# Attention normalisation: the broadcast of 1/l as two bf16 halves, and the causal mask on VectorE

**Profile.** How to read it: one execution, slowest core, us unless ns; L and a number is a source line. 1 busy time by engine, 2 the same in 40 slices (tenths; PEclk the granted TensorE clock), 3 DMA queues, 4 the chain that set the end, 5 groups by cost and what they waited for, 6 DMA issues and landing times.

```text
span 3557.1 us, 32513 instructions; the slowest of 8 cores (3528.6 to 3557.1 us)
## 1 busy us (share of the span) xinstructions
PE 2783.7 (78%) x10566; PEld 968.4 (27%) x10566; DVE 871.6 (25%) x1175; ACT 1071.3 (30%) x1914; POOL 325.8 (9%) x686
## 2 busy tenths in 40 slices
PE   1577734888888888990999877888788888887798
PEld 0233311222222223430444333333222222221343
DVE  0011101434343442332000000000244434343243
ACT  0000002555555552230111111111355555554121
POOL 1000001111111110001000000010211111112100
PEclk8788866888888899995999988999888888888899
DMA  9533357000000008998777667787400000001754
GB/s 149 113 73 73 71 112 119 23 24 23 23 24 23 24 12 168 233 240 122 167 161 181 156 149 146 173 180 190 79 18 24 23 24 23 23 24 23 179 187 145
DMA packets 516114, 348.70 MB, mean 98 GB/s; under 512 B 347760, under 2 KB 497264, under 8 KB 507760
## 3 DMA queue, kind: packets, MB, share of 16 engines
q10 hardware_dynamic: 174336, 167.78, 16.3%
q1 hardware_dynamic: 248672, 119.05, 13.9%
q0 software_dynamic: 92944, 59.79, 13.3%
HBM read 287.33 MB, written 75.50 MB: 102 GB/s over the span
## 4 chain that ended last, share of the span: by engine, by line
PE 65%; DMA 21%; DVE 4%; issue 4%; ACT 3%; POOL 2%; SPq 0%; DVEq 0%; ACTq 0%; POOLq 0%
PE proj_ps L853 10%; PE proj_ps L301 8%; DMA vtok<-vstage 8%; PE c1op_ps L619 6%; PE c2op_ps L619 6%; PE a1l_ps L529 5%; PE a2l_ps L529 5%; PE a1c_ps L532 5%; PE a2c_ps L532 5%; PE a1s_ps L503 3%; PE a2s_ps L503 3%; DMA x2t_win<-x2t_spill 3%; PE a2bc_ps L413 2%; PE a1bc_ps L413 2%; DMA wqT<-wqrows 2%
## 5 line engine op out<-in xcount | busy, mean ns | idle before, releaser
L853 PE MATMUL proj_ps<-x2t_win,wagrp 128*128 128x512 bf16 x3072 | 710.8, 395 | 200.3 <-issue 87.9
L512 ACT ACTIVATE a1ptile<-a1s_ps,a1mbias 128x512 bf16<-128x512 f32 (+3 forms) x640 | 386.3, 623 | 376.3 <-PE a1s_ps L503 370.8
L512 ACT ACTIVATE a2ptile<-a2s_ps,a2mbias 128x512 bf16<-128x512 f32 (+3 forms) x640 | 386.8, 623 | 298.6 <-PE a2s_ps L503 293.3
L853 PEld LDWEIGHTS proj_ps<-x2t_win,wagrp 128*128 128x128 bf16 x3072 | 308.5, 101 | 602.6 <-issue 273.1
L301 PE MATMUL proj_ps<-xT,wqT 128*128 128x512 bf16 x1152 | 293.5, 422 | 158.6 <-DMA wqT<-wqrows 99.3
L529 PE MATMUL a1l_ps<-a1ptile,ones_c 128*1 128x512 bf16 (+3 forms) x640 | 237.3, 371 | 157.8 <-POOL a1ptile L518 109.9
L529 PE MATMUL a2l_ps<-a2ptile,ones_c 128*1 128x512 bf16 (+3 forms) x640 | 236.1, 369 | 81.8 <-POOL a2ptile L518 34.0
L405 DVE RECIPROCAL a1recl<-a1l_ps 1x512 f32<-1x512 f32 x64 | 213.8, 3341 | 137.2 <-PE a1c_ps L532 137.2
L405 DVE RECIPROCAL a2recl<-a2l_ps 1x512 f32<-1x512 f32 x64 | 213.8, 3340 | 136.1 <-PE a2c_ps L532 136.1
L532 PE MATMUL a1c_ps<-a1ptile,vtok 128*128 128x512 bf16 (+3 forms) x640 | 245.3, 383 | 0.0
L532 PE MATMUL a2c_ps<-a2ptile,vtok 128*128 128x512 bf16 (+3 forms) x640 | 243.3, 380 | 0.0
(11 more groups left out here) (134 smaller groups left out, 1748.1 us busy)
## 6 DMA issues: line engine op xcount, KB each, us to landing
x2t_win<-x2t_spill ACTq DMA_DIRECT2D x48, 2048.0 KB, 10.2
qf_spill<-qstage SPq DMA_DIRECT2D x128, 128.0 KB, 1.9
c1x_win<-x ACTq DMA_DIRECT2D x16, 1024.0 KB, 11.4
x_spill<-c1y_rows SPq DMA_DIRECT2D x16, 1024.0 KB, 11.0
c2x_win<-x_spill ACTq DMA_DIRECT2D x16, 1024.0 KB, 11.3
out<-c2y_rows SPq DMA_DIRECT2D x16, 1024.0 KB, 9.5
wagrp<-wa POOLq DMA_DIRECT2D x32, 480.0 KB, 18.0
wqrows<-wqkv POOLq DMA_DIRECT2D x18, 512.0 KB, 5.3
```

Source lines behind the costliest of these rows:

```text
L512: s.activation(ptile[sb_i][:, 0:n], sp[:, (q0 - w * 512):(q0 - w * 512) + n], AF.Exp, bias=mbias[:, hb:hb + 1])),
L853: last = t.matmul(pst[:, :], wg[:, c * (GF * 128) + g_in * 128: c * (GF * 128) + (g_in + 1) * 128], x2t_win[wbx][:, c * SW2:(c + 1) * SW2] ...
```

**Old kernel.**

| what | value |
|---|---|
| time, median of 2 runs | 3605.05 us (3584.37 to 3625.72) |
| profiled execution: its own time | 3558.64 us |
| profiled execution: span of the slowest core | 3557.1 us (cores 3528.6 to 3557.1) |
| TensorE matmul busy | 2783.7 us, 78% of the span |
| ScalarE busy | 1071.3 us, 30% |
| VectorE busy | 871.6 us, 25% |
| GpSimd busy | 325.8 us, 9% |
| exponentials L512, attention 1 and 2 | 386.3 and 386.8 us |
| reciprocals L405, attention 1 and 2 | 213.8 and 213.8 us, 64 each |
| masks L518, attention 1 and 2 | 108.1 and 108.2 us, 256 each, 425 and 428 ns |
| mean granted TensorE clock, core 5 | 0.866 |

**Task.**

```python
scores = jnp.einsum('bqhd,bkd->bhqk', q, k) * scale
scores = jnp.where(causal[None, None], scores, min_val)
attn = jax.nn.softmax(scores, axis=-1)
ctx = jnp.einsum('bhqk,bkd->bqhd', attn, v)
...
x = _layernorm(x + _L0_attn_ref(x, ...), axis=-1)
x = _layernorm(x + _L0_ffn_ref(x, ...), axis=-1)
```

**Patch.** The reciprocal row is split into a bf16 high part and a bf16 remainder, which are broadcast by two bf16 matmuls that accumulate in one bank instead of one float32 matmul. The split takes three ScalarE copies and one GpSimd subtraction. The causal masks go from GpSimd to VectorE, and in window 0 the reciprocal is emitted at step 3 instead of step 0.

```diff
@@ emit_recip
             tok_recip_bank[wb] = P.do(
                 "vector", (lambda v, lp=lp: v.reciprocal(recl[:, :], lp[0:1, :])),
                 waits=[tok_lpv_last, tok_bcast_copy], inc="ve")
-            ent[5] = tok_recip_bank[wb]
+            t1 = P.do("scalar", (lambda s: s.copy(recl_hb[:, :], recl[:, :])),
+                      waits=[tok_recip_bank[wb]], inc="ac")
+            t2 = P.do("scalar", (lambda s: s.copy(recl_hf[:, :], recl_hb[:, :])),
+                      waits=[t1], inc="ac")
+            t3 = P.do("gpsimd", (lambda g: g.tensor_sub(
+                recl_lf[:, :], recl[:, :], recl_hf[:, :])), waits=[t2], inc="gp")
+            t4 = P.do("scalar", (lambda s: s.copy(recl_lb[:, :], recl_lf[:, :])),
+                      waits=[t3], inc="ac")
+            ent[5] = [t1, t4]
@@ flush_norm
-                tok_bcmm = P.do("tensor", (lambda t: t.matmul(
-                    bc_ps[:, :], ones_rf[0:1, 0:128], recl[:, :], start=True, stop=True)),
+                tok_b1 = P.do("tensor", (lambda t: t.matmul(
+                    bc_ps[:, :], ones_r512[0:1, 0:128], recl_hb[:, :],
+                    start=True, stop=False)),
                     waits=[tok_recip, tok_bcast_copy,
                            st.tok_mbias[0], st.tok_mbias[1]], inc="mm")
+                tok_bcmm = P.do("tensor", (lambda t: t.matmul(
+                    bc_ps[:, :], ones_r512[0:1, 0:128], recl_lb[:, :],
+                    start=False, stop=True)),
+                    waits=[tok_b1], inc="mm")
@@ causal mask
                             tok_exp_bank[sb_i] = P.do(
-                                "gpsimd", (lambda g, sb_i=sb_i: g.tensor_mul(
+                                "vector", (lambda v, sb_i=sb_i: v.tensor_mul(
                                     ptile[sb_i][:, 0:128], ptile[sb_i][:, 0:128], mask01[:, :])),
-                                waits=[tok_exp_bank[sb_i]], inc="gp")
+                                waits=[tok_exp_bank[sb_i]], inc="ve")
@@ in the loop over steps
-                    if cc == (2 if w == 1 else 0) \
+                    if cc == (3 if w == 0 else 2 if w == 1 else 0) \
                             and len(pending_norm) == 1 and pending_norm[-1][5] is None:
                         emit_recip()
```

More of the change, by code:

```diff
@@ L376, in attn_block @@
         recl = sbT(f"{tag}recl", [1, 512], F32)
+        recl_hb = sbT(f"{tag}recl_hb", [1, 512], BF16)
+        recl_hf = sbT(f"{tag}recl_hf", [1, 512], F32)
+        recl_lf = sbT(f"{tag}recl_lf", [1, 512], F32)
+        recl_lb = sbT(f"{tag}recl_lb", [1, 512], BF16)
         bcast_sb = sbT(f"{tag}bcast_sb", [128, 512], F32)
```

**Predicted.** In attention TensorE was taken as near its limit, with ScalarE's in-order exponentials barely keeping pace. Stalls 20, broadcast -2, masks -1 and clock 7 make 24 us a head, 768 for 32 heads; 3605 + 768 = 4373, predicted 4370, range 4120 to 4540.

**Outcome.** New time over old: 1.2134, so slower.

| | before | after |
|---|---|---|
| time, median | 3582.9 us (10 runs, lowest 3551.16) | 4351.36 us (11 runs, lowest 4319.96) |
| ratio after to before | | 1.2134, 95% interval 1.2085 to 1.2183 |
| span of the slowest core, profiled execution | 3557.1 us | 4316.6 us |
| granted clock by core | 0.866 to 0.872 | 0.793 to 0.801 |

The change makes the kernel 768 us slower by the medians (4351.36 less 3582.9). Some executions have the cores of one die at a lower granted clock and take some per cent longer; ratios here are from executions without this, and where a kernel had few of them its lowest time is given beside the median.

What follows compares the result with a forecast made beforehand.

Steps and rivals of the forecast that it cites:

- stalls behind the reciprocal and the split, less the masks' waits: Attention stages: ScalarE standing still costs 20 us a head over four windows; 1 us of GpSimd mask waits comes off.
- low clock behind the new stalls: Windows 2 and 3: each new 5 us stall brings a 1.2 GHz stretch on TensorE, 3.5 us each, 7 a head.
- cheaper broadcast: Two bf16 matmuls with a wait between replace a float32 broadcast of two 0.75 us matmuls, saving 2 us a head.
- The mechanism: Attention stages: the first split copy, queued before the next exponentials, makes ScalarE stand still during the 3.34 us reciprocal.
- The length of a stall: One normalisation from the reciprocal's start: reciprocal, three ScalarE copies, GpSimd subtraction and hand-overs, 6.5 us.
- The masks: TensorE's 144 us of waits for GpSimd's masks, mostly inside the new stalls, so credited with only 1 us a head.

**Why the prediction was right.**

The forecast was 4370 us with a range of 4120 to 4540, and 4351 was measured. The main cause is that the split's copies stand in ScalarE's queue behind the reciprocal, ahead of the exponentials that TensorE needs: TensorE waited 552 us for exponentials where it had waited 19. With the split alone, the masks and the place of the reciprocal as before, the kernel took 4360 us. With the same four operations on VectorE it took 3644 us at the lowest, and with the same copies on ScalarE but emitted some steps later 3800 us at the lowest, 3841 in the median. The loss lies in where they stand, much more than in their work.

A head has four windows of queries and so four reciprocals and splits; at the end of window 0 a short chain of dependent operations finds the next head's maximum. The terms, each with what the two traces show, over both attention stages (32 heads) of the slowest core:

| term of the forecast | forecast, us | measured, us |
|---|---|---|
| stalls behind the reciprocal and the split, less the masks' waits | 19 x 32 = 608 | 642 |
| low clock behind the new stalls | 7 x 32 = 224 | 178 |
| cheaper broadcast | -2 x 32 = -64 | -35 |
| sum | 768 | 785 |
| what both stages grew by | | 775 |

The mechanism was right. That the sum came within 10 us of the measured one is partly luck: the stalls were 34 us more than forecast, the clock 46 less, the broadcast's gain 29 less, and these errors offset each other. The measured terms add up to 10 us more than the stages grew by, since the busy times of matmuls overlap: a group of three at the lower level is busy 0.67 us longer, but takes 0.64 us longer.

**The stalls.** TensorE's wait for exponentials rose from 19.4 to 552.1 us and the one for the first step of the maximum's chain from 9.8 to 212.3. The 143.9 us of waits for GpSimd's masks went, 40.4 came for masks on VectorE, 26.2 in place of 7.2 for the broadcast's input, and 8.9 less fell on the context's multiplication: together 533 + 203 - 144 + 40 + 19 - 9 = 642. The length of a stall was forecast as 3.3 for the reciprocal, 1.8 for copies, 1.0 for the subtraction and 0.4 for hand-overs, 6.5 us; it is 3.34, 1.86, 1.25 and the rest hand-overs, and ScalarE was away from exponentials for 7.0 us. For windows 0 to 3 of a head the forecast was 6.3, 2.7, 5.5 and 5.5 us; TensorE's new waits for the chain and for exponentials, as the mean of heads, are 7.3, 3.1, 5.9 and 5.6.

That it is the waiting was tested by itself: a copy of one element behind each reciprocal, 0.19 us of work, in the old kernel, made it 335 us slower. The other candidate, the masks queueing behind a long reciprocal on VectorE and the later place of window 0's reciprocal, is refuted: with these alone four cores at the old kernel's granted clock took 3520 to 3547 us, where the old kernel's eight had 3529 to 3557.

The reason why nothing overtakes is that ScalarE runs its queue in order. The trace shows it: the scores for the next exponentials were there, and three exponentials ran back to back, in 1.82 us, as soon as the last copy was out. The Trainium skill says the same in PSUM — Partial Sum Buffer, section Engine vs sequencer instructions: "ScalarE/VectorE/GpSimdE queues are strict FIFO." The trace agrees: no exponential ran in the 7.0 us.

**The clock.** Matmuls of scores, sums and contexts, the same number and shape, were busy 1418.6 us before and 1597.0 after, 178 us more. Behind TensorE's 64 waits of 5 us or more for exponentials a 512-column matmul takes 0.58 us for 3 to 8 us, in the median 4.4, and 0.38 later. As the mean of heads the busy time of these matmuls rose by 2.3 us in window 2 and 2.4 in window 3, not by the 3.5 forecast for each; another 1.1 us fell in window 1, for which the forecast had nothing. With useless matmuls in the stalls the granted clock rose from 0.80 to 0.87 and some 80 to 105 us came back. In the Trainium skill, TensorE: Matmul & The Clock Gate, section What's actually happening, the clock is gated by how busy the engine has been, with 1.2 GHz when idle and 2.4 GHz when busy. This trace agrees: 0.58 and 0.38 us are the two levels, and the filled stall of window 3 ended at the higher one.

**The broadcast.** From its start to the next matmul the broadcast with two bf16 matmuls takes 0.84 us at the higher clock, where the float32 one took 1.05, and 1.26 where it took 2.00 at the lower. Three of a head's four ran at the higher level before: 3 x 0.21 + 0.74 = 1.4 us a head, 44 us in all, if that had stayed. It did not: 44 of 126 ran at the lower level after, 28 before, so the gain is 35 us, against 64 forecast.

**The masks.** I gave them too much. Of the 143.9 us that TensorE waited for GpSimd's masks, 82.7 were one wait at the start of attention 1. There the first mask stood in GpSimd's queue behind its issues of output-weight loads, the last at 581.5 us. With the masks gone from GpSimd one wait of 71.6 us took its place: the first subtraction stood behind the same issues; and with neither on GpSimd a wait of 57 us came instead (last section). Only some 61 us were the masks' own, and VectorE's masks still cost 40. It was a small term, so the sum held.

**Where the work is put.** The split on VectorE, in the same queue as the reciprocal, still leaves the kernel some 80 to 90 us slower than the old one: TensorE waits 3.8 us longer for the next head's maximum in each head, and that is more than the broadcast gives back. What is left open is how the 335 us of the bare wait and the added work of 1.86 us of copies and 1.25 us of subtraction divide the rest of the loss among them; the clock enters into each, and the version with late copies kept a wait of 141 us at the broadcast, so it is no clean measure of the work. There TensorE waited only 10 us more for exponentials than in the old kernel, so the copies' own time in ScalarE's queue is a small part.

**What to carry to other kernels.**

Before an operation is given to an engine, ask what stands behind it in that engine's queue, and when its input will be there; a free share of 70% is no answer, since a wait at the head of the queue holds up everything behind it. Here 1.9 us of copies, four times a head, on an engine with that much to spare cost 24 us a head. Put a dependent chain on the engine that makes its input, or emit it where its input is surely done and the result not yet needed, and count the waits of all links in both directions.

**What the runs showed of the hardware that was not expected.**

- The reciprocal of a row of one partition and 512 elements takes 3.34 us on VectorE, some eight times a copy of the same row there (0.42 us).
- The row's copy took 0.62 us on ScalarE and 0.42 on VectorE, its subtraction 1.25 us on GpSimd and 0.68 on VectorE.
- More work made a kernel faster: 1,508 useless matmuls in TensorE's stalls took some 80 to 105 us off. The matmuls that the kernel needs were busy 134 us less, at a granted clock of 0.87 and not 0.80.
- Start of attention 1: in every version TensorE has one wait of 56 to 88 us, whichever engine it is booked on (82.7 on GpSimd before, 71.6 on ScalarE after, about 57 on VectorE with the split there). It ends within 15 us of the issue of the output weights' last load. Where nothing on GpSimd is waited for, SyncE's queue holds it: with the split on VectorE, VectorE's third multiplication of a context stands 60.4 us for an earlier context's store to memory, which frees the buffer, and SyncE issues that store at 589.0 us, behind 16 transposes of the output weights that keep its queue from 494.4 to 588.9 us. With the masks and the later reciprocal alone the same multiplication stands 62.7 us. Both queues, GpSimd's and SyncE's, would have to be cleared for this wait to go; that was not tested.
